# A new order of the steps of all engines in a fused conv, attention and experts kernel on eight cores

### Which function is being tuned?

```python
x = L0_attn_x                                       # [2, 1024, 256]
x = x + gated_conv(layernorm(x))                    # w_in, 4 taps, silu * D * silu(gate), w_out
z = layernorm(x)
h = layernorm(z) * ln1_w + ln1_b
# 16 heads of 128, rotary, causal softmax, f32
a = softmax(mask(rope(h @ wq + bq) @ rope(h @ wk + bk).T / sqrt(128))) @ (h @ wv + bv)
y = z + a @ wo + bo
# 4 experts, the top 2 of them weighed by softmax
m = sum(comb[:, e] * (gelu(ln2(y) @ we1[e] + be1[e]) @ we2[e] + be2[e]))
out = x + (y + m)
```

### What does the change do?

The numbers in the three tables of nominal times are replaced, and nothing else: the same instructions with the same operands and semaphores, in another order on each engine. The numbers are those of a schedule worked out with longer times for the copies that swap the two halves of a head (`swap`) and shorter ones for the maxima of the scores (`max`). In pairs 3 to 6 TensorE's order differs by one step: the short scores of the first head (`S`, second number) come after the two `V` products and not before them. In the conv layer VectorE takes `z_norm` of the first half after the last taps of the second half and not before the third block's, and GpSimd takes `z_power` of the first half after `gated` of the second block. On TensorE, `tokens` of the third quarter comes ahead of the last `z_turn`. Rows that are left out change in the same manner; `PAIR_START` and `PAIR_PERIOD` stay.

```diff
...
 CONV_AT = {
-    "tap0": [[-460.07, -238.44, -171.86, -166.14], [-112.67, -85.02, 4.35, 18.67]],
-    "tap1": [[-459.77, -230.36, -168.49, -149.3], [-98.39, -84.52, 4.43, 26.08]],
-    "tap2": [[-444.08, -230.06, -166.77, -135.51], [-85.17, -54.33, 5.53, 26.32]],
-    "gated": [[-198.89, -112.14, -45.82, -32.85], [13.73, 69.36, 169.21, 169.25]],
-    "z_power": [[40.32, 163.97], [528.77, 528.81]],
-    "z_norm": [[-0.4, 31.13], [275.59, 307.75]],
-    "z_turn": [[24.23, 69.58], [105.25, 153.81]],
-    "tokens": [[69.54, 82.92], [154.22, 156.76]],
+    "tap0": [[-457.97, -238.43, -220.8, -164.83], [-69.98, -55.31, -31.07, 4.01]],
+    "tap1": [[-445.37, -235.48, -171.36, -140.15], [-56.97, -52.58, -31.03, 21.76]],
+    "tap2": [[-444.99, -222.16, -164.94, -135.51], [-43.58, -36.61, -13.65, 24.05]],
+    "gated": [[-199.34, -112.63, -33.93, -33.89], [185.56, 199.34, 266.7, 279.38]],
+    "z_power": [[264.24, 267.22], [668.24, 668.28]],
+    "z_norm": [[24.79, 103.79], [240.84, 602.9]],
+    "z_turn": [[24.26, 69.58], [103.42, 301.81]],
+    "tokens": [[69.54, 82.92], [301.77, 301.93]],
...
 PAIR_START = 959.21
 PAIR_PERIOD = 26.98
 PAIR_AT = {
-    "proj": [[-808.53, -805.22, -726.29, -726.25, -645.97, -645.93], [-500.07, -55.42, -16.09, -9.62, -7.69, -7.65], [-25.5, -23.71, -20.91, -14.08, -9.94, -9.9], [-26.32, -23.72, -23.68, -16.53, -12.18, -5.53], [-27.42, -21.94, -21.9, -15.43, -8.11, -5.64]],
-    "swap": [[-612.91, -308.61, -161.4, -67.43, -50.84, -50.8], [-67, -59.76, -19.96, -17.2, -13, -9.1], [-26.1, -23.83, -23.75, -10.53, -8.43, -7.39], [-21.9, -13.71, -13.67, -11.92, -4.2, -2.57], [-28.14, -12.56, -12.52, -9.89, -3.14, -2.49]],
-    "S": [[-478.26, -115.82, -23.91, -3.2], [-4.95, -4.87, 3.31, 6.21], [-9.3, -4.82, 2.19, 6.95], [-5.41, -4.76, 0.82, 5.16], [-6.54, 1.2, 2.62, 2.66]],
-    "max": [[-31.76, -31.67, 0.02, 0.56], [-9.03, -0.44, 12.61, 18.23], [7.2, 9, 9.32, 18.28], [1.08, 5.45, 5.49, 19.54], [1.05, 4.45, 6.73, 6.77]],
-    "norm_long": [[32.94, 42.11], [42.38, 60.96], [37.59, 55.15], [37.18, 55.45], [39.22, 95.16]],
-    "norm_short": [[39.03, 42.5], [42.72, 62.52], [38.04, 61.25], [40.82, 60.29], [52.54, 94.54]],
-    "V": [[44.62, 44.7], [52.44, 52.48], [48.63, 48.67], [49.37, 49.41], [47.22, 47.26]],
+    "proj": [[-839.17, -657.36, -628.59, -628.55, -603.86, -603.82], [-496.23, -479.17, -24.37, -11.22, -5.22, -5.18], [-26.08, -23.72, -22.55, -14.51, -12.87, -11.83], [-26.35, -23.63, -23.59, -16.86, -12.14, -11.12], [-26.83, -23.83, -23.79, -15.68, -13.55, -10.4]],
+    "swap": [[-694.88, -305.32, -263.23, -68.73, -57.97, -57.93], [-68.36, -60.12, -20.14, -17.38, -14.26, -11.3], [-26.18, -25.03, -22.09, -10.58, -8.61, -8.16], [-21.9, -14.51, -14.47, -5.24, -4.17, -2.65], [-16.87, -14.63, -14.59, -8.72, -4.6, -2.45]],
+    "S": [[-563.81, -455.54, -169.72, -2.51], [-5.07, 0.51, 3.73, 11.28], [-2.29, 0.59, 3.27, 3.92], [-5.4, -1.52, 0.79, 3.77], [-7.95, 1.19, 1.66, 1.7]],
+    "max": [[-7.94, -7.9, -1.37, -1.33], [-11.5, -11.46, 17.86, 18.95], [6.93, 7.48, 18.12, 18.35], [0.75, 1.39, 2.02, 19.21], [0.63, 1.82, 10.38, 10.42]],
+    "norm_long": [[-3.39, 33.07], [47.34, 55.44], [48.52, 56.19], [45.14, 55.03], [55.43, 107.66]],
+    "norm_short": [[3.81, 70], [47.38, 55.03], [49.59, 56.61], [46.67, 55.11], [93.64, 107.15]],
+    "V": [[46.18, 51.06], [49.13, 49.49], [51.2, 52.73], [49.16, 49.24], [46.76, 46.8]],
...
 SPLIT_AT = {
-    "vo_lo": [[-943.29, 29.16], [63.19, 75.77], [67.19, 86.59], [64.28, 84.17], [113.61, 113.65], [93.61, 93.65], [72.7, 72.78]],
+    "vo_lo": [[-833.97, -342.37], [42.98, 78.89], [75.41, 82.54], [76.85, 81.93], [111.07, 113.69], [95.51, 98.84], [77.27, 80.6]],
...
```

More of the change, by code:

```diff
@@ L79 @@
 CONV_AT = {
-    "wi_hi": [[-3750.22, -3216.66, -3216.58, -1838.82]],
-    "wi_lo": [[-571.55, -571.11, -535.06, -230.32]],
-    "wo_scale": [[-219.85]],
+    "wi_hi": [[-2083.66, -1905.39, -1214.28, -1214.24]],
+    "wi_lo": [[-553.4, -553.36, -460.05, -434.8]],
+    "wo_scale": [[-221.54]],
     "wo_hi": [[-190.85]],
[L84 to L94, removed]
[4 rows of a table removed]
@@ L99 @@
-    "gate": [[-900.45, -808.6, -301.58, -129.54], [-120.34, 1.42, 7.53, 11.18]],
-    "silu": [[-860.45, -295.43, -131.11, -128.46], [1.34, 1.38, 7.57, 16.12]],
-    "gated": [[-198.89, -112.14, -45.82, -32.85], [13.73, 69.36, 169.21, 169.25]],
[L102 to L105, removed]
@@ L106 @@
-    "z_aggr": [[-60.85, 4.39], [202.81, 249.44]],
-    "z_eps": [[-34, 5.37], [204.9, 305.78]],
-    "z_power": [[40.32, 163.97], [528.77, 528.81]],
-    "z_norm": [[-0.4, 31.13], [275.59, 307.75]],
-    "z_turn": [[24.23, 69.58], [105.25, 153.81]],
[L111 to L126, removed]
-    "tokens": [[69.54, 82.92], [154.22, 156.76]],
-    "tok_hi": [[42.02, 122.39], [426.57, 911.14]],
-    "tok_lo": [[101, 192.32], [920.28, 958.88]],
+    "wo_lo": [[-65.21]],
@@ new lines @@
+    "stat": [[-681.01, -605.98], [-460.33, -460.29]],
+    "aggr": [[-653.23, -603.89], [-459.97, -459.05]],
+    "eps": [[-649.79, -583.23], [-458.08, -455.74]],
+    "power": [[-207.33, -205.4], [-199.42, -199.38]],
+    "norm": [[-594.37, -582.05], [-454.64, -231.03]],
+    "turn": [[-121.22, -121.18], [-83.23, -83.15]],
+    "x_hi": [[-2061.58, -1797.37], [-131.48, -119.01]],
+    "x_lo": [[-532.36, -492.4], [-141.16, -140.05]],
+    "in": [[-121.14, -102.29, -102.25, -101.41, -101.37, -100.19, -100.15, -83.19], [-81.91, -67.02, -66.98, -66.94, -58.63, -27.25, -27.21, 24.18]],
@@ new lines @@
+    "rows": [[-982.08, -893.36, -269.36, -184.5], [-112.5, -89.93, -51.9, 7.76]],
[4 rows of a table added]
+    "gate": [[-893.32, -848.32, -113.11, -112.96], [-56.47, -55.83, 4.62, 15.9]],
+    "silu": [[-893.18, -341.66, -113.33, -112.92], [-55.87, -55.79, 7.87, 20.22]],
+    "gated": [[-199.34, -112.63, -33.93, -33.89], [185.56, 199.34, 266.7, 279.38]],
+    "h_hi": [[-843.59, -127.01, -112.55, -107.6], [-12.93, -0.3, 21.21, 24.72]],
+    "h_lo": [[-161.62, -34.59, -33.36, -33.32], [264.79, 264.83, 417.14, 417.18]],
@@ new lines @@
+    "out": [[-63.45, -63.41], [94.46, 94.5]],
+    "x2": [[-36.57, -36.41], [151.54, 240.8]],
+    "z_aggr": [[-36.53, -9.5], [151.97, 240.92]],
+    "z_eps": [[-36.47, 23], [195.86, 241]],
+    "z_power": [[264.24, 267.22], [668.24, 668.28]],
+    "z_norm": [[24.79, 103.79], [240.84, 602.9]],
+    "z_turn": [[24.26, 69.58], [103.42, 301.81]],
+    "h1_f": [[21.53, 111.61], [264.29, 296.58]],
+    "h1_h": [[138.67, 145.63], [845.92, 861.86]],
+    "h1_l": [[138.75, 148.84], [846.64, 861.94]],
+    "exp_set": [[254.79]],
@@ new lines @@
+    "own_rows": [[24.22], [102.84]],
+    "own_x2": [[21.45], [258.96]],
+    "own_stat": [[100.82], [241.04]],
+    "own_aggr": [[103.98], [258.66]],
+    "own_eps": [[138.71], [845.85]],
+    "own_power": [[584.64], [706.97]],
+    "own_norm": [[150.6], [859.65]],
+    "own_base": [[1029.25], [1062.8]],
+    "own_turn": [[98.03], [301.89]],
+    "own_f": [[233.82], [298.29]],
+    "own_h": [[240.88], [861.9]],
+    "own_l": [[240.96], [899.11]],
+    "tokens": [[69.54, 82.92], [301.77, 301.93]],
@@ L130 @@
+    "tok_hi": [[41.88, 148.8], [447.51, 447.55]],
+    "tok_lo": [[105.95, 148.51], [918.52, 918.56]],
 }
@@ L135 @@
 PAIR_AT = {
-    "proj": [[-808.53, -805.22, -726.29, -726.25, -645.97, -645.93], [-500.07, -55.42, -16.09, -9.62, -7.69, -7.65], [-25.5, -23.71, -20.91, -14.08, -9.94, -9.9], [-26.32, -23.72, -23.68, -16.53, -12.18, -5.53], [-27.42, -21.94, -21.9, -15.43, -8.11, -5.64]],
-    "cos": [[-95.33, -56.25, -48.94, -45.48, -36.04, -36], [-57.53, -26.36, -25.37, -17.62, -12.52, -11.17], [-30.17, -9.48, -8.99, -3.99, 0.7, 0.86], [-18.24, -9.55, -7.34, -3.18, -2.06, 1.04], [-20.24, -9.32, -7.3, -2.57, -1.16, 1.16]],
@@ L138 @@
-    "swap": [[-612.91, -308.61, -161.4, -67.43, -50.84, -50.8], [-67, -59.76, -19.96, -17.2, -13, -9.1], [-26.1, -23.83, -23.75, -10.53, -8.43, -7.39], [-21.9, -13.71, -13.67, -11.92, -4.2, -2.57], [-28.14, -12.56, -12.52, -9.89, -3.14, -2.49]],
-    "sin": [[-149.61, -91.78, -69.93, -24.72, -9.96, 11.02], [4.25, 13.51, 15.98, 16.82, 25.58, 37.73], [11.13, 15.95, 23.75, 34.93, 36.71, 36.75], [10.06, 21.05, 21.09, 29.72, 35.43, 35.51], [10.16, 15.17, 16.29, 31.93, 34.41, 36.19]],
-    "add": [[-71.17, -54.16, -46.12, -43.58, -32.74, -32.7], [-27.38, -25.49, -17.8, -14.26, -12.32, -9.15], [-17.23, -9.42, -8.71, -3.34, 0.82, 0.92], [-17.82, -7.38, -7.3, -2.1, 0.62, 1.78], [-17.85, -7.34, -6.84, -2.25, 1, 4.21]],
@@ L141 @@
-    "r_hi": [[-240.76, -76.22, -52.41, -52.37, -45.56, -45.52], [-59.53, -17.93, -16.48, -14.82, -8.67, 0.92], [-23.87, -21.18, -20.95, -9.18, -7.13, -7.05], [-21.28, -13.59, -12.36, -3.99, -2.49, -2.41], [-21.18, -12.44, -12.29, -3.32, -2.38, 1.24]],
-    "r_lo": [[-54.73, -46.25, -40.5, -40.16, -31.71, -31.63], [-25.41, -20.5, -14.18, -13.85, -11.25, -6.75], [-16.26, -8.01, -6.4, -2.42, 1.38, 1.42], [-17.7, -7.22, -3.75, -1.44, 1.45, 1.82], [-17.6, -6.62, -4.28, -1.87, 1.57, 6.52]],
```

(47 more changed lines are left out.)

### What did one profiled run look like?

The page is one execution under the profiler, slowest core; times in us unless marked ns, Lnnn a source line. Parts: engine busy times, 40 slices in busy tenths (PEclk is TensorE's granted clock), DMA queues, the critical chain, the costliest instruction groups (busy, mean ns, idle before and its releaser), DMA issues.

```text
span 307.0 us, 4710 instructions; the slowest of 8 cores (303.8 to 307.0 us)
## 1 busy us (share of the span) xinstructions
PE 280.7 (91%) x1688; PEld 242.5 (79%) x1688; DVE 227.2 (74%) x481; ACT 197.3 (64%) x374; POOL 193.7 (63%) x204
## 2 busy tenths in 40 slices
PE   8997898877786999999999999999999989888996
PEld 7865697865564788889898888888988979777995
DVE  2796497586899889777978887887888885422685
ACT  1466738527788779668777787787878774421160
POOL 1055978723787768568649748939746786875321
PEclk9997999789799999999999999999999999999999
DMA  6980000010040102001200400300020204012001
GB/s 152 308 286 10 0 2 1 0 68 3 0 137 1 61 9 68 2 0 67 73 0 1 139 0 2 137 0 3 26 114 0 69 0 138 1 70 68 2 0 34
DMA packets 7390, 15.77 MB, mean 51 GB/s; under 512 B 1860, under 2 KB 3912, under 8 KB 7240
## 3 DMA queue, kind: packets, MB, share of 16 engines
q1 hardware_dynamic: 7368, 15.48, 15.6%
HBM read 15.22 MB, written 0.26 MB: 50 GB/s over the span
## 4 chain that ended last, share of the span: by engine, by line
PE 66%; DVE 15%; ACT 11%; issue 3%; POOL 3%; DVEq 0%; ACTq 0%; POOLq 0%
PE b_ps_ring L987 18%; PE b_ps_ring L936 15%; PE b_ps_t L971 6%; PE b_ps_long L957 5%; ACT b_swp L837 5%; DVE a_ps_in L540 4%; PE a_ps_out L596 3%; PE b_ps_ring L998 3%; PE b_ps_w L1006 3%; PE b_ps_short L957 3%; PE a_ps_in L661 3%; PE a_ps_out L675 2%; POOL b_swp L803 2%; DVE b_ps_ring L889 2%; DVE b_ps_ring L882 1%
## 5 line engine op out<-in xcount | busy, mean ns | idle before, releaser
L837 ACT ACTIVATE b_swp<-b_ps_ring,bias 64x512 f32<-64x512 f32 (+1 forms) x96 | 58.8, 612 | 12.4 <-PE b_ps_ring L936 10.5
L803 POOL TENSOR_TENSOR b_swp<-b_swp,rope 128x512 f32<-128x512 f32 x32 | 41.3, 1291 | 35.0 <-ACT b_swp L837 34.3
L882 DVE SCALAR_TENSOR_TENSOR b_ps_ring<-b_ps_ring,bias,rope 128x512 f32<-128x512 f32 x32 | 24.1, 754 | 10.6 <-ACT b_swp L837 10.4
L889 DVE TENSOR_TENSOR b_ps_ring<-b_ps_ring,b_swp 128x512 f32<-128x512 f32 (+1 forms) x48 | 29.2, 608 | 2.4 <-POOL b_swp L803 1.3
L971 PE MATMUL b_ps_t<-ident,b_prob_long 128*128 128x128 f32 x128 | 25.8, 276 | 1.9 <-DVE b_both_l L907 1.3
L224 POOL TENSOR_TENSOR qk_l<-raw_qk,qk_h 128x512 fp32r<-128x512 f32 x20 | 26.3, 1314 | 0.5
L233 POOL TENSOR_TENSOR vo_l<-raw_vo,vo_h 128x512 fp32r<-128x512 f32 x20 | 25.6, 1286 | 0.4
L936 PE MATMUL b_ps_ring<-h_h,qk_h 128*128 128x512 f32 x64 | 22.9, 439 | 3.2 <-DVE b_k_l L893 2.1
L858 ACT ACTIVATE b_both_h<-b_ps_t 128x512 fp32r<-128x512 f32 (+1 forms) x32 | 17.4, 544 | 12.6 <-PE b_ps_t L971 12.4
L845 ACT ACTIVATE b_k_h<-b_ps_ring 128x512 fp32r<-128x512 f32 x32 | 19.1, 599 | 9.4 <-DVE b_ps_ring L889 9.3
L987 PE MATMUL b_ps_ring<-b_both_h,tok_h 128*128 128x512 f32 (+1 forms) x64 | 23.5, 367 | 1.7 <-DVE b_both_l L907 1.7
(11 more groups left out here) (238 smaller groups left out, 867.2 us busy)
## 6 DMA issues: line engine op xcount, KB each, us to landing
raw_qk<-w_qk_dram SPq DMA_DIRECT2D x10, 512.0 KB, 3.3
raw_vo<-w_vo_dram SPq DMA_DIRECT2D x10, 512.0 KB, 3.3
a_x<-x_dram SPq DMA_DIRECT2D x4, 256.0 KB, 6.3
a_wi<-w_in_t_dram SPq DMA_DIRECT2D x4, 256.0 KB, 6.3
rope<-rope_dram SPq DMA_DIRECT2D x1, 1024.0 KB, 10.6
a_wo<-w_out_t_dram SPq DMA_DIRECT2D x1, 512.0 KB, 8.2
mask<-mask_dram SPq DMA_DIRECT2D x1, 512.0 KB, 10.3
rope_own<-rope_own_dram SPq DMA_DIRECT2D x1, 256.0 KB, 10.9
```

What stands on the lines that cost most here:

```text
L803: nc.gpsimd.tensor_tensor(swp[:, k % 2, 0:n], swp[:, k % 2, 0:n], table(1, r), ALU.mult).then_inc(sin_done, 1)
L837: ins = nc.scalar.activation(swp[to, k % 2, 0:n], ring("proj", k, p)[of, 0:n], ACT.Identity, bias=sh.bias[of, int(r < 2), head:head + 1])
L882: nc.vector.scalar_tensor_tensor(out=ps, in0=ps, scalar=sh.bias[:, int(r < 2), head:head + 1], in1=table(0, r), op0=ALU.add, op1=ALU.mult) ...
L889: nc.vector.tensor_tensor(ps, ps, swp[:, k % 2, 0:n], ALU.add).then_inc(added, 1)
```

### What were the times without the change?

| | us |
|---|---|
| median of 3 runs (lowest, highest) | 308.71 (308.04, 309.12) |
| the profiled execution, its own time | 308.79 |
| span of the slowest core in it | 307.0 |
| spans of all cores | 303.8 to 307.0 |
| TensorE busy (matmuls) | 280.7 (91%) |
| VectorE busy | 227.2 (74%) |
| ScalarE busy | 197.3 (64%) |
| GpSimd busy | 193.7 (63%) |

### What was predicted before the run?

TensorE was taken to bound the middle of the attention, so gains lay before it. 308.7 us less 0.6 us in the conv layer, with the pairs' gains and the losses taken as about equal, gave 308.1 us, range 305.6 to 311.2 us.

### Faster or slower?

New time over old: 0.9917, so faster.

The kernel with the new order takes **306.16 us** (median of 4 runs, 305.59 to 306.46), the kernel before 308.82 us in the same comparison: a ratio of 0.9917, 95% interval 0.9899 to 0.9935, or 2.7 us less. The profiled execution of after took 305.59 us with a span of 303.8 us on its slowest core.

A forecast was written before the change was run, and what follows sets the result against it.

The forecast's parts named there:

- The normalization ahead of the last taps: Conv layer: with taps first, second half's gated products start up to 1.2 us sooner; half counted as won, 0.6 us.
- The pairs, the tenths won and lost: First two pairs and last: some tenths spared where TensorE waits for copies, taken as offset by later steps; net nothing.
- the later sine and the later tokens: Third quarter's tokens delay conv layer's last turn; GpSimd work precedes each pair's sine multiply (1291 ns); loss about equals the tenths.
- The middle of the attention: 176 to 203 us: TensorE busy 26.89 of 27 us at full clock, so at most about 0.1 us a pair to win.
- The way to the other side: Five pairs: later scores and sine multiply leave TensorE short some 0.5 us each, 311.2 us; slower by over 0.3%: 0.32.

### Why the direction was right and the size too small

The forecast was 308.1 us, 0.6 us less than before, in a range of 305.6 to 311.2 us. The kernel takes 306.16 us, 2.7 us less. The range held it, and faster was given the best chance, but the sum itself lay only 0.2% below the time before. That the kernel became faster was in part luck: the one gain that the sum names, 0.6 us in the second half of the conv layer, did not come, and what made the kernel faster had no term in it.

**The main cause is TensorE's clock, for which the sum had no term.** The forecast read from the profile that TensorE ran at a granted clock of 0.91 and 0.90 from 20 to 95 us and said that some time was lost to it, and then counted only waits. In the profiled execution of before the eight cores had 16 stretches at half speed, each behind waits of TensorE, with matmul pairs of 1.05 us in place of 0.63 us; in that of after they had 4, and over all executions the mean clock rose from 0.9873 to 0.9947. With the order left alone and TensorE's waits filled with products of the identity matrix that nobody reads, the old kernel takes 305.31 us, a ratio of 0.9884 (0.9861 to 0.9908). With waits filled in both orders, the new one (304.36 us, the middle of two executions) is ahead by about 1.0 us and not by 2.7. So at least some 1.7 us of the gain are clock.

Most of the other 1.0 us is clock too. From the first product of the conv layer to the last instruction a core at full clock takes 288.9 to 289.1 us in the old order and 288.6 to 288.9 us in the new one; the slowest core of before, with four stretches, took 294.0 us (307.0 - 12.99). So the order itself is worth about 0.3 us, and the rest of what parts the filled kernels is in the main that the slowest core of the filled old order still has a stretch near 95 us (a span of 303.4 to 303.5 us, a mean clock of 0.994), while that of the filled new one (302.4 to 302.5 us) has none. The 0.3 us lie ahead of the last rounding of the conv layer's input, which comes 17.7 us behind the first product in the old order and 17.4 us in the new one. From that rounding to the last low part of the probabilities it is 234.47 us in the old order and 234.52 us in the new one, both at full clock; core 3 of before, the slowest, took 237.93 us for it. A smaller blur is that the moment at which the first product starts differs by up to 1.6 us among the cores of one execution.

On the cores compared here the clock has two levels, full and half (2.4 and 1.2 GHz). Whether a core of the old order has the stretch between 24 and 30 us goes with the moment at which its first product starts. The four cores of before that started by 13.29 us have it, the four that started at 13.46 us or later don't. The Trainium skill says of this clock, in "TensorE: Matmul & The Clock Gate", section "Part 1: The HAM clock gate", that "the default state is throttled, and activity releases the throttle", and that the number of matmuls run at the low clock at a kernel's start differs from run to run of one kernel. This case agrees with the first: with TensorE's waits filled, 13 of the 16 stretches are gone. Of the second it shows the like among the cores of one execution, which had from one to four stretches before.

**The normalization ahead of the last taps: wrong.** The forecast let the second half of the conv layer win 0.6 us because the taps no longer wait for the normalization of the first half (1.21 us). The taps gained little by that: at full clock the last of them ends 36.8 us behind the conv layer's first product in the old order and 36.6 us in the new one, and the last low part of the gated products is ready at 41.2 us in both. The normalization itself then became the late step: TensorE now waits 1.06 us for it, beyond the products of the identity that the kernel already has there, where the old order had no such wait, and the output products of the second half begin at 42.4 us and not at 41.8. Between the first and the last low part of the attention's input (`h_l`, 14.3 us at full clock in the old order) the new order takes 15.0 us. So in place of 0.6 us won, this part got longer by 0.7 us, which the steps behind it give back.

**The pairs, the tenths won and lost: nearly right in sum.** The forecast set what an order with longer swaps and shorter maxima wins against the later sine and the later tokens, and counted nothing. At full clock, from the first to the last low part of the pairs, keys and queries at the start and probabilities at the end, the old order takes 192.2 us and the new one 191.8 us, so 0.4 us were won there.

**The middle of the attention: right.** It was read as full, with at most 0.1 us a pair to win: 26.89 us busy of 27 before, 26.79 after.

**The way to the other side: not taken.** It had TensorE run short by 0.5 us in each of five pairs, for 311.2 us. With 26.79 us busy of 27 in the middle of the attention, that is not there.

**What in the order removes the stretches is shown in part.** With the new order in the conv layer alone the kernel takes 307.26 us, and none of its cores has a low clock from 54 to 84 us, where before had 10 stretches; with the new order behind the conv layer alone they are there. In the old order, two products of the identity ahead of the first turn (transpose) of the second half cut a wait from 1.21 to 0.48 us, and the low clock from 64 to 70 us, on five of eight cores before, was gone from all. With the new end of the conv layer alone the waits at that place are 1.30 and 0.88 us, and six cores have it. Left open is why the new order, with waits of 0.82 and 0.88 us there, escapes it, and which of its steps takes away the one from 54 to 59 us.

### What carries over to other kernels?

Where the granted clock is under 1.00 in a stretch with many short waits, cost that clock as a term of its own, per core and per stretch, before costing any reordering: here it was worth more than what the rearrangement of five engines wins at full clock, about 0.3 us. Fill the waits with unused products in a control run of both orders; two orders compare only at the same clock. And look at the slowest core, before the one that had collected most stretches, and not at the mean.

### What was not expected of the hardware?

Two waits of 0.56 and 1.21 us, with 0.64 us of work between them, were followed by half clock on five of eight cores of the kernel before. In the new order a single wait of 2.36 us, ahead of the second half's first product, was followed by it on one of eight cores, and with the new order in the conv layer alone, where that wait is the same, on five of eight. The cost of one stretch was not fixed either: that between 24 and 30 us delays the rounding of the second half's input by 1.6 us (from 17.7 to 19.3 us behind the first product), and the one near 95 us costs 1.5 us in the old order and 1.0 us in the new one. And the 1.21 us of the normalization are in the main one instruction: of the four that normalize the first half, one takes 1.4 us in either order and the other three 0.4 us, the first of them in the old order and the last in the new one. Why is not shown.
